# Attention scores with the keys of two images on separate partition halves, and another order of steps in the first experts

### Which function is being tuned?

```python
def _L0_attn_ref(x, Wq, bq, Wk, bk, Wv, bv, beta):
    ...
    Q = jnp.einsum('bsd,ed->bse', x, Wq) + bq
    K = jnp.einsum('bsd,ed->bse', x, Wk) + bk
    V = jnp.einsum('bsd,ed->bse', x, Wv) + bv
    attn = jnp.einsum('bse,bte->bst', Q, K) / sqrt_d
    ...
    for n, T in enumerate(NUM_SCALES):      # 24.0, 720.0
        bias = bias + beta[n] * jnp.cos(two_pi * absdiff / T)
    scores = jax.nn.softmax(attn + bias[None, :, :], axis=-1)
    return jnp.einsum('bst,bte->bse', scores, V)

def _L0_ffn_ref(x, Wr, W1s, b1s, W2s, b2s, W1p, b1p, W2p, b2p):
    ...
    shared = gelu(x @ W1s + b1s) @ W2s + b2s
    rw = jax.nn.softmax(x @ Wr, axis=-1)
    topw, topi = jax.lax.top_k(rw, K)       # K = 2 of E = 8
    ...
    h = gelu(jnp.einsum('bsd,edf->bsef', x, W1p) + b1p)
    priv = jnp.einsum('bsef,efd->bsed', h, W2p) + b2p
    routed = jnp.einsum('bsed,bse->bsd', priv, mask)
    return shared + routed
```

### Which lines change?

Keys of group 0 stay on partitions 0 to 63 and those of group 1 on partitions 64 to 127 (K, K_low, K_rows, each 128 x 2048), and the queries are held on both halves (Q, Q_low, Q_rows). An exponential step multiplies four pairs of half-array products: high keys with high queries, low keys with high queries, high keys with low queries, and 33 rows of bias and maximum. A chunk of a maximum step is 512 keys of each group. The copies of keys on VectorE go away, the low queries and the bias rows are copied across the halves by transfers, and the row maximum is written twice by ScalarE. In the first experts the down products come one step later, the gates are computed ahead of the last block's normalisation, the norm steps of a block are spread over more slots, and the bias product reads 128 rows with zeros in place of 9.

```diff
     def keep_keys(self, act, g):
         act.wait_ge(self.k_mm, g + 1)
+        act.activation(self.K[:, self.columns(0, g)], self.k_ps[g % 2][:, :], ACT.Identity,
+                       bias=self.bias[:, 1:2]).then_inc(self.k_ready, 1)
...
-        for b in range(B):
-            rows = slice(b * C, (b + 1) * C)
-            act.activation(self.K[rows, self.columns(b, g)], self.k_ps[g % 2][rows, :], ACT.Identity,
-                           bias=self.bias[rows, 1:2]).then_inc(self.k_ready, 1)
...
     def low_keys(self, dve, g):
-        dve.wait_ge(self.k_ready, B * (g + 1))
-        for b in range(B):
-            rows, cols = slice(b * C, (b + 1) * C), self.columns(b, g)
-            dve.scalar_tensor_tensor(out=self.KX[0:C, cols], in0=self.k_ps[g % 2][rows, :], scalar=self.bias[rows, 1:2],
-                                     in1=self.K[rows, cols], op0=ALU.add, op1=ALU.subtract).then_inc(self.k_low_ready, 1)
-        for b in range(B):
-            rows, other, cols = slice(b * C, (b + 1) * C), slice((1 - b) * C, (2 - b) * C), self.columns(b, g)
-            dve.tensor_copy(self.K[other, cols], self.K[rows, cols]).then_inc(self.k_copied, 1)
+        dve.wait_ge(self.k_ready, g + 1)
+        cols = self.columns(0, g)
+        dve.scalar_tensor_tensor(out=self.K_low[:, cols], in0=self.k_ps[g % 2][:, :], scalar=self.bias[:, 1:2],
+                                 in1=self.K[:, cols], op0=ALU.add, op1=ALU.subtract).then_inc(self.k_low_ready, 1)
...
+    def copy_rows_across(self, sp):
+        sp.wait_ge(self.q_rows_in, 16 * (4 * BIAS_ROWS + 1))
+        sp.dma_start(self.Q_rows[C + 1:C + SCORE_ROWS, :], self.Q_rows[1:SCORE_ROWS, :]).then_inc(self.q_rows_copied, 16)
+
+    def copy_low_across(self, sp, g):
+        sp.wait_ge(self.q_low_ready, B * (g + 1))
+        for b in range(B):
+            rows, other, cols = slice(b * C, (b + 1) * C), slice((1 - b) * C, (2 - b) * C), self.columns(b, g)
+            sp.dma_start(self.Q_low[other, cols], self.Q_low[rows, cols]).then_inc(self.q_low_in[g], 16)
...
     def scores(self, pe, g, s, cp, bank):
         for a in range(2):
-            rows, ks = slice(a * C, (a + 1) * C), slice((2 * cp + a) * QB, (2 * cp + a + 1) * QB)
-            mm = pe.matmul(bank[:, a, :], (self.Q if a else self.QX)[rows, qs], self.K[rows, ks], start=True, stop=True)
+            rows = slice(a * C, (a + 1) * C)
+            mm = pe.matmul(bank[:, a, :], self.Q[rows, qs], self.K[rows, cp * QB:(cp + 1) * QB], start=True, stop=True)
...
+        products = (given.K, given.Q, C), (given.K_low, given.Q, C), (given.K, given.Q_low, C), (given.K_rows, given.Q_rows, SCORE_ROWS)
...
-                        for a in range(2):
-                            keys = slice((2 * u + a) * P, (2 * u + a + 1) * P)
-                            pe.matmul(exp_ps[n_exp % 2][:, a, :], K[:, keys], Q[:, qs], start=True, stop=False)
-                            mm = pe.matmul(exp_ps[n_exp % 2][:, a, :], KX[0:SCORE_ROWS, keys], QX[0:SCORE_ROWS, qs],
-                                           start=False, stop=True)
+                        for i, (keys, queries, used) in enumerate(products):
+                            for a in range(2):
+                                mm = pe.matmul(exp_ps[n_exp % 2][:, a, :], keys[half(a, used), u * P:(u + 1) * P],
+                                               queries[half(a, used), qs], start=i == 0, stop=i == len(products) - 1)
...
-                        act.activation(QX[MAX_ROW:SCORE_ROWS, g * QB:(g + 1) * QB], turned[0:1, :], ACT.Copy).then_inc(nm_rows, 1)
+                        for a in range(2):
+                            act.activation(given.Q_rows[a * C:a * C + 1, g * QB:(g + 1) * QB], turned[0:1, :], ACT.Copy).then_inc(nm_rows, 1)
...
-NORM_SLOTS = {0: ("mean", "centre"), 1: ("variance", "root"), 2: ("scale",), 3: ("flip",)}
+NORM_SLOTS = {0: ("mean", "centre"), 2: ("variance", "root"), 4: ("scale",), 5: ("flip",)}
...
-            steps += [(name, 0, 0) for name in BEFORE_GATES] + [("gates", 0, 0)]
+            steps += [("gates", 0, 0)] + [(name, 0, 0) for name in BEFORE_GATES]
...
-        n = b - lag - 1
+        n = b - down_lag
...
-    EARLY, GB, LAG = (3, PER, 6) if gated else (1, 4, 3)
+    EARLY, GB, LAG, DOWN_LAG = (3, PER, 6, 7) if gated else (1, 4, 3, 5)
...
-                                pe.matmul(o_ps[half(a), :], b2[half(a, E), :], gate_t[half(a, E), nb % 2, :],
+                                pe.matmul(o_ps[half(a), :], b2[:, a, :], gate_t[:, nb % 2, :],
```

More of the change, by code:

```diff
@@ L203, in _ @@
                 sp.wait_ge(gains_in, 32)
+                for g in range(2):
+                    given.copy_low_across(sp, g)
             @block.tensor
@@ L288, in _ @@
                         if g == 0:
-                            pe.wait_ge(given.q_ready, 4)
-                            pe.wait_ge(given.k_copied, B * 2)
+                            pe.wait_ge(given.q_ready, 2)
+                            pe.wait_ge(given.k_ready, 2)
                         elif g == 1:
@@ L705 @@
 GATED_WIDTH = 2 * P * (-(-NE * F1 // P)) + NE
-BIAS_ROW, BIAS_ROWS = C, 4
+BIAS_ROWS = 4
 ROW_COLS = BIAS_ROWS * TOKENS // P
-MAX_ROW = 96
-SCORE_ROWS = MAX_ROW + 1
+SCORE_ROWS = 33
 Q_COPIES = 5
@@ L723, in attention0_steps @@
 def attention0_steps():
-    steps = [("max", 0, i) for i in range(1, MAX_STEPS, 2)]
+    steps = [("max", 0, i) for i in range(MAX_STEPS) if i % KEY_CHUNKS >= 2]
     ahead = iter([("max", g, i) for g in range(1, B * NQ) for i in range(MAX_STEPS)])
@@ L763 @@
 PERIOD = 720
-SPREAD = PERIOD + 1024
+SECOND_IMAGE = N % PERIOD
+SPREAD = PERIOD + 2 * SECOND_IMAGE
 LOWEST = -3e38
@@ L785, in __init__ @@
         self.t = t
-        self.Q, self.QX = sb("Q", [P, TOKENS], F16), sb("Q_extra", [P, TOKENS], F16)
-        self.K, self.KX = sb("K", [P, TOKENS], F16), sb("K_extra", [P, TOKENS], F16)
+        self.Q, self.Q_low, self.Q_rows = (sb(n, [P, TOKENS], F16) for n in ("Q", "Q_low", "Q_rows"))
+        self.K, self.K_low, self.K_rows = (sb(n, [P, N], F16) for n in ("K", "K_low", "K_rows"))
         self.rows, self.rows_high, self.rows_low = (
@@ L802, in __init__ @@
         self.with_bias = sb("with_bias", [P, 3, 1024], BF16)
-        self.early_mm, self.early_read, self.k_copied = sem("early_mm"), sem("early_read"), sem("k_copied")
+        self.early_mm, self.early_read = sem("early_mm"), sem("early_read")
+        self.q_low_in, self.q_rows_copied = [sem(f"q_low_in{g}") for g in range(NQ)], sem("q_rows_copied")
         self.q_mm, self.k_mm = sem("q_mm"), sem("k_mm")
@@ L829, in load_rest @@
         sp.dma_start(self.last_wv[:, :], t["at0_wv"][C - 1:C, 0:C].broadcast_to([P, C])).then_inc(self.w_in, 16)
-        sp.dma_start(self.KX[BIAS_ROW:SCORE_ROWS, :], t["at0_k_rows"]).then_inc(self.k_rows_in, 16)
-        zeros = slice(4 * BIAS_ROWS, MAX_ROW - BIAS_ROW)
-        sp.dma_start(self.QX[BIAS_ROW + zeros.start:MAX_ROW, :], t["at0_k_rows"][zeros]).then_inc(self.q_rows_in, 16)
+        for a in range(2):
+            sp.dma_start(self.K_rows[a * C:a * C + SCORE_ROWS, :], t["at0_k_rows"][:, a * N:(a + 1) * N]).then_inc(self.k_rows_in, 16)
+        zeros = slice(1 + 4 * BIAS_ROWS, SCORE_ROWS)
+        sp.dma_start(self.Q_rows[zeros, :], t["at0_k_rows"][zeros]).then_inc(self.q_rows_in, 16)
         sp.wait_ge(self.w_in, 16 * 7)
-        sp.wait_ge(self.k_rows_in, 16)
+        sp.wait_ge(self.k_rows_in, 16 * 2)
     def load_high_rows(self, sp):
@@ L850, in copy_rows @@
             for r in range(BIAS_ROWS):
-                at = BIAS_ROW + i * BIAS_ROWS + r
-                sp.dma_start(self.QX[at:at + 1, :], part[r * each:(r + 1) * each, :]).then_inc(self.q_rows_in, 16)
+                at = 1 + i * BIAS_ROWS + r
+                sp.dma_start(self.Q_rows[at:at + 1, :], part[r * each:(r + 1) * each, :]).then_inc(self.q_rows_in, 16)
+    def copy_rows_across(self, sp):
[6 more added lines that the diff above has]
+            sp.dma_start(self.Q_low[other, cols], self.Q_low[rows, cols]).then_inc(self.q_low_in[g], 16)
     def scale_rows(self, act):
@@ L919, in keep_keys @@
         act.wait_ge(self.k_mm, g + 1)
-        for b in range(B):
-            rows = slice(b * C, (b + 1) * C)
-            act.activation(self.K[rows, self.columns(b, g)], self.k_ps[g % 2][rows, :], ACT.Identity,
-                           bias=self.bias[rows, 1:2]).then_inc(self.k_ready, 1)
+        act.activation(self.K[:, self.columns(0, g)], self.k_ps[g % 2][:, :], ACT.Identity,
+                       bias=self.bias[:, 1:2]).then_inc(self.k_ready, 1)
     def keep_queries(self, act, g, bank):
         act.wait_ge(self.q_mm, g + 1)
-        for out in (self.QX[0:C, :], self.Q[C:2 * C, :]):
-            for b in range(B):
+        for b in range(B):
+            for a in range(2):
                 rows = slice(b * C, (b + 1) * C)
-                act.activation(out[:, self.columns(b, g)], bank[rows, :], ACT.Identity,
```

(52 more changed lines are left out.)

17 lines of the change are left out of this document (8 added, 9 removed).

### Where does the old version spend its time?

The page is one execution under the profiler, slowest core; times in us unless marked ns, Lnnn a source line. Parts: engine busy times, 40 slices in busy tenths (PEclk is TensorE's granted clock), DMA queues, the critical chain, the costliest instruction groups (busy, mean ns, idle before and its releaser), DMA issues. The chain is left out here.

```text
span 806.2 us, 10794 instructions; the slowest of 8 cores (797.0 to 806.2 us)
## 1 busy us (share of the span) xinstructions
PE 704.6 (87%) x4076; PEld 264.1 (33%) x4076; DVE 506.2 (63%) x912; ACT 383.3 (48%) x489; POOL 207.0 (26%) x251
## 2 busy tenths in 40 slices
PE   4884799999999999998789899959977999989385
PEld 2330233333333333333223232227763323223121
DVE  3979555656665565501396966664776999940476
ACT  2175345444454544453756556402345364769240
POOL 4825400303001010101580612314452351010200
PEclk9985799999999999999899999988987889999689
DMA  6001200000000000000834152401000000000055
GB/s 159 4 1 31 62 0 1 1 4 0 4 1 4 3 1 4 1 4 4 194 148 159 54 186 77 159 1 43 1 1 1 1 1 1 1 2 2 7 143 159
DMA packets 15323, 32.88 MB, mean 41 GB/s; under 512 B 5469, under 2 KB 8226, under 8 KB 14967
## 3 DMA queue, kind: packets, MB, share of 16 engines
q1 hardware_dynamic: 15272, 32.20, 13.7%
HBM read 30.98 MB, written 0.43 MB: 39 GB/s over the span
## 5 line engine op out<-in xcount | busy, mean ns | idle before, releaser
L961 DVE CUSTOM_DVE_ANT_0 at_with_bias<-at_max_ps,at_spread 128x1024 bf16<-128x1024 f32 x115 | 140.8, 1224 | 91.4 <-PE at_max_ps L955 91.4
L1112 ACT ACTIVATE at_probs<-at_exp_ps 128x1024 f32<-128x1024 f32 x128 | 124.3, 1022 | 137.8 <-PE at_exp_ps L1069 137.8
L1082 PE MATMUL at_o_ps<-at_probs,at_V 128*64 128x512 f32 x512 | 124.0, 605 | 0.0
L2119 DVE TENSOR_TENSOR moe_hidden<-moe_hidden,moe_gate_wide 128x2048 f32<-128x2048 f32 (+1 forms) x43 | 87.7, 2056 | 30.6 <-DMA moe_gate_wide<-moe_gates_scratch 29.7
L1068 PE MATMUL at_exp_ps<-at_Q,at_K 128*128 128x512 f16 x256 | 99.6, 389 | 0.0
L1069 PE MATMUL at_exp_ps<-at_Q_extra,at_K_extra 97*128 97x512 f16 x256 | 99.0, 387 | 0.0
L2288 ACT ACTIVATE moe_hidden<-moe_up,moe_b 128x1024 f32<-128x1024 f32 x72 | 76.6, 1112 | 43.4 <-PE moe_up L2208 42.9
L2240 PE MATMUL moe_o_ps<-moe_hidden,moe_w 128*64 128x512 f32 x332 | 83.0, 615 | 12.8 <-DVE moe_hidden L2119 12.5
L584 POOL TENSOR_TENSOR ln_centred<-H,ln_stats 128x256 f32<-128x256 f32 (+1 forms) x11 | 14.0, 1269 | 277.1 <-DVE ln_stats L579 277.1
L1748 ACT ACTIVATE at_probs<-at_exp_ps 128x1024 f32<-128x1024 f32 (+1 forms) x69 | 63.2, 974 | 22.7 <-PE at_exp_ps L1705 15.8
L2202 PE MATMUL moe_up<-X,moe_w_high 64*128 64x512 f16 x168 | 53.5, 400 | 6.0 <-ACT moe_act_out L2294 3.5
(11 more groups left out here) (358 smaller groups left out, 1106.0 us busy)
## 6 DMA issues: line engine op xcount, KB each, us to landing
moe_gate_wide<-moe_gates_scratch SPq DMA_DIRECT2D x40, 512.0 KB, 5.1
moe_whole<-moe_w_dram SPq DMA_DIRECT2D x2, 704.0 KB, 8.6
moe_whole<-moe_w_dram SPq DMA_DIRECT2D x2, 576.0 KB, 6.9
moe_gate_wide<-moe_gates_scratch SPq DMA_DIRECT2D x6, 192.0 KB, 14.5
inv_rows<-x_rows_dram SPq DMA_DIRECT2D x4, 264.0 KB, 5.6
inv_chan<-x_chan_dram SPq DMA_DIRECT2D x2, 512.0 KB, 5.9
X_high<-X SPq DMA_DIRECT2D x10, 64.0 KB, 1.9
moe_w<-moe_w_dram SPq DMA_DIRECT2D x1, 576.0 KB
```

What stands on the lines that cost most here:

```text
L961: return dve.tensor_tensor_reduce(self.with_bias[:, scratch, :], bank[:, :, :].rearrange("p a q -> p (a q)"), self.spread[:, start:start + ...
L1082: mm = pe.matmul(o_ps[half(a), :], V[:, tile, b, :], probs[:, n_pv % PROBS, a, :], start=(u == 0), stop=(u == UNITS - 1))
L1112: act.activation(probs[:, n % PROBS, :, :], exp_ps[n % 2][:, :, :], ACT.Exp, scale=1 / SCORE_SCALE).then_inc(exp_done, 1)
L2119: eng.tensor_tensor(tile, tile, gate_wide[:, (m - 1) % GB, :, :].unsqueeze(1).broadcast_to([P, TPU, B, QB]), ALU.mult).then_inc(weighted, 1)
```

### What were the times without the change?

| what | us |
|---|---|
| median of 3 executions | 808.61 (806.74 to 811.1) |
| the profiled execution | 808.07, its span 806.2 on core 3 |
| TensorE busy over the span | 704.6 (87%) |
| VectorE / ScalarE / GpSimd busy | 506.2 / 383.3 / 207.0 |
| 100 to 300 us, in the first attention | TensorE 99% busy, granted clock 1.00; VectorE 61%, ScalarE 46% |
| 60 to 85 us, setup and first maxima | VectorE 21.95 busy of 25, TensorE 11.46, clock 0.58 |
| 395 to 420 us, first experts | TensorE 21.47 busy of 25, clock 0.93 |

### What did the forecast say?

The prediction took TensorE, without gaps in the first attention, as the bound there, and VectorE at the end of the stage ahead. Savings of 10.6 + 3.5 + 4 = 18 us gave 790.5 us, range 783 to 799.

### Did it help?

Run time went down by 1.6%.

The changed kernel takes 795.81 us (median of 4, 794.22 to 796.6) where the kernel before takes 808.63: a ratio of 0.9838, with a 95% interval of 0.9815 to 0.9861, or 12.8 us less. The profiled execution took 794.22 us. The forecast was 790.5 us, with 783 to 799 as its range.

The account below looks back on a forecast made before the run.

Parts of the forecast that it names:

- Changes of form: First attention, TensorE: both switches between maxima and exponentials go, 0.19 us in each of 56 pairs, 10.6 us.
- the second copy of the row maximum on ScalarE: First attention: the added ScalarE copy of the row maxima fits while TensorE sums values.
- Half-array products side by side, at the old pitch: First attention: twice as many score products, two at a time on the halves, pitch 0.22 us, eight slots costing the same.
- The route to a slower kernel: First attention: pairs fail to overlap, one slot lost in 128 key steps, 28 us, ending at 818 us; slower given 0.04.
- The new transfers of queries and bias rows across the halves: Ahead of the first attention's exponential products: these transfers land before they are needed.
- Less work while keys are projected: Stage ahead of first attention: VectorE drops copies and a remainder (3.1 us), fewer ScalarE activations before first maxima; 3.5 us.
- The first experts: First experts: a step more before the down product and earlier gates halve TensorE's 8.1 us wait for gated tiles, 4 us.

Follow-up runs that it names:

- the experts part alone: Only the change's lines for the first experts (gate order, norm slots, later down product), on the kernel before with its old attention: 806.73 us, ratio 0.9974.
- The attention part alone: The changed kernel with the lines of the first experts put back as before: 799.63 us, ratio 0.9879 to the kernel before.

### Why was the prediction right or wrong?

The kernel became faster by 12.8 us (ratio 0.9838, interval 0.9815 to 0.9861), and the main cause is that TensorE, which never idles in the first attention, no longer changes between the half-array form of the products for the row maxima and the full-array form of those for the exponentials. Each such change had cost 0.1 us, two in each of the 56 pairs of key steps that have both (a key step multiplies 256 keys with 512 queries), and the stretch that holds these pairs fell from 259.4 to 249.7 us. A kernel that got rid of the same changes in the opposite way, with the maxima over the full array and one slot of 0.22 us more for each step, took 822.8 us in its one run; 822 follow if a change between the forms costs 0.1 us, 833 if the 0.1 us belong to the maxima and not to the form. In that kernel a pair grew by 0.21 us, where the two slots alone would have made 0.44.

Point by point:

- **Changes of form: 10.6 us forecast, 9.7 measured.** Right in mechanism. Five blocks gave 1.55 us each (the middle ones 36.82 to 35.27), 0.194 us a pair, against a forecast of 0.19. What is missing lies for the most part in block 0, which gave 0.5 us: in its first pairs TensorE's granted clock is 0.5, the lower level of 1.2 GHz (slots of 0.43 us), after a stretch in which it was busy 11.46 of 25 us, and it waits for VectorE. With the old attention this block took 39.2, 40.2 and 39.65 us in three kernels, and with the new one 38.6 to 38.7 in four, so that the 0.5 us could as well have been 1.5. The last block, which has no maxima, lost 0.3 us that the forecast left out: exponentials of half-array form now follow full-array products there (0.24 us became 0.33 once, and another such place grew by 0.1), and the second copy of the row maximum on ScalarE, which was said to fit, holds TensorE up by 0.1 us. The Trainium skill says in "TensorEngine Tiling (Array Packing)", section Key Properties, that changing the tiling mode drains TensorE; the traces agree that a change takes time, with 0.31 to 0.32 us from product to product across one and 0.22 us without.
- **Half-array products side by side, at the old pitch.** Right. Pairs follow each other at 0.22 us, those of 33 rows too, of which no row of before could tell. The route to a slower kernel, 28 us for a lost slot in each key step, didn't come about. The new transfers of queries and bias rows across the halves landed 1.76 us or more before the first exponential product, as forecast.
- **Less work while keys are projected: 3.5 us forecast, 3.2 measured.** Close in size, in part by luck, and only half right in mechanism. The forecast took 3.1 us from VectorE, where the stage ended, and the rest from fewer activations of ScalarE ahead of the first maximum. The first maximum came 2.7 us sooner (56.65 to 53.9 us, medians of eight cores). Of the time that VectorE saved behind it only some 0.7 us came through (25.6 us from the first maximum to the first turn of the row maxima became 24.95), as the stage now ends on ScalarE: VectorE finished its early maxima 2 us ahead of ScalarE's last copy. TensorE's granted clock has a share in it. It fell to 0.5 while keys were projected, ahead of the first maximum, on all eight cores in the trace of before, and on three in that of the changed kernel. TensorE had been busy 8.3 to 9.3 of the 11 us from 36 to 47 us on every core of both, so that its work ahead of the fall doesn't tell the cores apart. Where it stayed at 1.00 the time from the first copy of keys on ScalarE to the first turn was 33.6 us with the old attention (in the kernel with the experts part alone) and 30.8 with the new one, 2.8 us less; where it was at 0.5 nearly throughout, it was 36.4 and 34.4 us, 2.0 less. So the change itself is worth 2.0 to 2.8 us there, and the rest of the 3.2 goes with the clock of these two executions.
- **The first experts: 4 us forecast, nothing gained in the whole change.** This is the step that failed. The forecast said that one more step between gating and the down product, and gates computed sooner, would take half of an 8.1 us wait of TensorE for gated tiles. That wait did go down: on the median core from 5.7 to 2.7 us (the 8.1 us were those of the slowest core). But TensorE's wait for the next block's gates grew from 3.4 to 8.0 us. Both are waits for VectorE, which from its first weighed tile needs about 25 us to reach the next block's gates in either kernel (25.0 before, 24.5 after); TensorE got there sooner and waited there. What counts is when VectorE can start, and it started later: 19.9 us after the first up product, where before it was 18.2, though the first gates were computed 2.9 us sooner (6.4 in place of 9.3).
- **What held VectorE back, a cost that the forecast put at nothing: the store of the gates waits while loads ahead of it are under way.** The gates go to DRAM and come back spread over the partitions, and the store is issued just behind the loads of the second experts' weights, 352 KB the largest. From store to first gate transfer it took 2.7 us before, 6.05 us after. With these three loads issued behind the gate transfers it took 2.35 us, and the changed kernel 792.24 us, 3.6 us less; in the kernel before the same move is worth nothing that can be measured (807.92 us, ratio 0.9991, interval 0.9972 to 1.0009). The attention part alone took 799.63 us, and 795.77 with the loads moved; its experts' stretch took 230.5 us, where before took 226.8, and 226.0 with the loads moved. So with the new attention the loads ahead of the store are dear and with the old one they are not; with them out of the way the new attention is worth 12.2 us. The Trainium skill says in "DMA: Bandwidth & Descriptors", section Queues, rings and completion order, that the semaphore increment of a transfer "lands only after every earlier write from that SDMA engine"; the gap of 6.05 us with the loads ahead and 2.35 us without agrees. It doesn't show that rule alone: in the changed kernel the first gate transfer went 1.3 and 0.6 us before the 352 KB load had landed on two of eight cores, and no run tells waiting behind these writes from sharing the DMA engines with them.
- **What the experts part is worth.** With the loads out of the way it gave 3.5 us by the times (795.77 to 792.24), and with the loads ahead 3.8 (799.63 to 795.81, not clear of noise); alone on the kernel before, 2 us. But the experts' stretch shows only 1.3 us of the 3.5 (226.0 to 224.7) and 0.8 of the 2, and the wait moved there too: 5.7 us for gated tiles and 3.7 for gates became 1.4 and 8.5. So the forecast of half the wait, 4 us, was too much for what its mechanism gives, even without the loads in the way.

Left open: why these loads, issued at the same point of the stage, take longer to land with the new attention. The gap is 2.7 us before and 6.5 us with the attention part alone, where it scatters from core to core, from 3.1 to 8.5 us. Kernels with the old attention are not all as low as the one before: 4.0 us with the experts part alone, 4.5 us with the maxima over the full array. No run told an effect of where the tensors lie in memory from one of how the cores meet at the DRAM.

### What carries over to other kernels?

On an engine that never idles, look at the distance from start to start where the form of the products changes, not at their durations: with 0.22 us a product, two changes at 0.1 us each cost almost a product, and half-array pairs side by side got rid of them here at no cost in slots. A wait that a longer lag removes may only move to the next thing that the same engine delivers; ask when that engine can start, and how long it needs from there. Small stores that others wait for belong ahead of large loads that nobody waits for yet: the move of one line was worth 3.6 us in the changed kernel, and nothing that can be measured in the kernel before. Before a difference of a few us in a short stretch is put down to a change, compare cores at the same granted clock.

### What did the runs show of the hardware?

- At the granted clock of 1.00 a change between full-array and half-array products of 512 float16 columns costs 0.1 us in either direction (0.31 to 0.32 us from start to start, against 0.22); between 128 and 97 rows there is none (0.22 us), and between 64 and 33 rows none (0.22 us). A change to the 128*64 form of the value products costs it too, from 64*128 (0.31 us), from 97*128 and from 33*128 (0.31 us each).
- Two half-array products on different halves run together, pair behind pair at 0.22 us, those of 33 rows too.
- From the issue of a store of two 16 KB pieces to that of the transfer that waits for it, it took 1.8 to 3.9 us on single cores with the second experts' loads moved behind it, and 1.9 to 8.5 us with them ahead, a load of 352 KB among them. The listing of transfers of the changed kernel (KB, and us from issue to landing, core 0) has that load:

```profile
moe_w<-moe_w_dram SPq DMA_DIRECT2D x1, 352.0 KB, 9.5
```

On the slowest core of the kernel with the attention part alone it took 11.4 us, and on that of the changed kernel with the loads moved 4.3 us.
